# Output projections of seven units in three single-rate passes, with the calls in a new order

**Profiler page.** The page is one execution under the profiler, slowest core; times in us unless marked ns, Lnnn a source line. Parts: engine busy times, 40 slices in busy tenths (PEclk is TensorE's granted clock), DMA queues, the critical chain, the costliest instruction groups (busy, mean ns, idle before and its releaser), DMA issues. The chain is left out here.

```text
span 380.0 us, 9255 instructions; the slowest of 8 cores (377.7 to 380.0 us)
## 1 busy us (share of the span) xinstructions
PE 358.0 (94%) x3422; PEld 314.2 (83%) x3422; DVE 295.9 (78%) x625; ACT 262.3 (69%) x702; POOL 212.9 (56%) x188
## 2 busy tenths in 40 slices
PE   8878899999999999999999999999999989999995
PEld 4545768898999989999998999989878747999895
DVE  3899989889988896996989799698433667667765
ACT  3653775888887887887888697886855144576563
POOL 0367468349454754774674465692040345799754
PEclk9699999999999999999999999999999999999998
DMA  6920130400320140070024007204601049600000
GB/s 185 318 73 3 59 112 0 160 11 3 90 82 2 55 170 3 2 218 8 2 78 149 0 14 237 64 2 143 192 19 39 0 125 300 243 0 3 0 3 28
DMA packets 8684, 30.33 MB, mean 80 GB/s; under 512 B 1920, under 2 KB 2656, under 8 KB 7488
## 3 DMA queue, kind: packets, MB, share of 16 engines
q1 hardware_dynamic: 8352, 29.22, 24.6%
q10 hardware_dynamic: 288, 0.52, 0.4%
HBM read 29.47 MB, written 0.26 MB: 78 GB/s over the span
## 5 line engine op out<-in xcount | busy, mean ns | idle before, releaser
L1365 POOL TENSOR_TENSOR Wl<-W,Wh 128x512 fp32r<-128x512 f32 x48 | 63.2, 1325 | 42.5 <-ACT Wh L962 32.6
L396 PE MATMUL ps<-hh,Wh 128*128 128x256 f32 x192 | 57.0, 318 | 3.0 <-DVE KQ L1500 1.0
L1373 POOL TENSOR_TENSOR U<-Araw,ident 128x512 f16<-128x512 f32 (+1 forms) x32 | 41.0, 1297 | 22.6 <-DVE Araw L1542 22.6
L1017 ACT ACTIVATE XZ<-ps 128x512 f16<-128x512 f32 x80 | 47.2, 601 | 9.3 <-PE ps L473 8.9
L397 PE MATMUL ps<-hh,Wl 128*128 128x256 f32 x192 | 50.5, 285 | 0.0
L1567 DVE TENSOR_TENSOR N<-ps,mlev 128x256 f16<-128x256 f32 x96 | 38.3, 415 | 7.0 <-PE ps L460 6.6
L396 PEld LDWEIGHTS ps<-hh,Wh 128*128 128x128 f32 x192 | 36.9, 192 | 6.5 <-issue 4.8
L1500 DVE SCALAR_TENSOR_TENSOR rawv<-ps,W,rawv 128x255 f32<-128x255 f32 (+2 forms) x96 | 41.6, 474 | 0.8
L401 PE MATMUL ps<-hl,Wh 128*128 128x256 f32 x192 | 38.9, 284 | 0.0
L1025 ACT ACTIVATE Y<-ps 128x512 f32<-128x512 f32 x48 | 28.8, 600 | 13.8 <-PE ps L491 12.6
L397 PEld LDWEIGHTS ps<-hh,Wl 128*128 128x128 f32 x192 | 37.2, 194 | 0.2
(11 more groups left out here) (219 smaller groups left out, 1018.4 us busy)
## 6 DMA issues: line engine op xcount, KB each, us to landing
W<-in_wh SPq DMA_DIRECT2D x7, 1552.0 KB, 9.3
F_rest<-in_fw SPq DMA_DIRECT2D x16, 384.0 KB, 11.2
WO<-in_wo SPq DMA_DIRECT2D x8, 512.0 KB, 3.8
W<-in_fw SPq DMA_DIRECT2D x8, 384.0 KB, 6.4
W<-in_wh SPq DMA_DIRECT2D x1, 1280.0 KB, 9.0
late<-in_wmod_rest SPq DMA_DIRECT2D x1, 1024.0 KB, 5.9
esel<-in_esel SPq DMA_DIRECT2D x1, 528.0 KB, 10.2
On<-in_wmod SPq DMA_DIRECT2D x2, 256.0 KB, 4.4
```

The source lines that it names most:

```text
L396: pe.matmul(out, Wh[s][:, b, h, :], k.hh[:, h, :], start=(h == 0), stop=False)
L1017: ins = act.activation(both, bank(step).rearrange("p (w j b) -> p w j b", w=2, b=b), ACT.Copy)
L1365: pool.tensor_tensor(Wl[s][:], projection_weights(n, step), Wh[s][:].bitcast(fp32), ALU.subtract) \
L1373: pool.tensor_tensor(out[:, 4 * c:4 * c + 4, :], Araw[:, c].rearrange("p b v t -> p (b v) t"), k.ident[:].unsqueeze(1).broadcast_to([P, 4, ...
```

**Old kernel.**

- time, median of 3 runs: 382.71 us (382.14 to 422.86)
- the profiled execution's own time: 381.77 us
- its span on the slowest core: 380.0 us
- TensorE matmul busy: 358.0 us, 94%
- VectorE busy: 295.9 us, 78%
- ScalarE busy: 262.3 us, 69%
- GpSimd busy: 212.9 us, 56%

**Computes.**

```python
def _reference_tuple_inner(x, W_qkv, W_z, W_b, W_a, conv_w, dt_bias, A_log, norm_w, W_out):
    ...
    state, o = jax.lax.scan(step, init, xs)
    out = o.transpose(1, 0, 2, 3, 4).reshape(Bn, Tn, NV, DV)
    out = _rmsnorm(out, norm_w).reshape(Bn, Tn, NV * DV)
    out = out * jax.nn.silu(z)
    y = out @ W_out.T
    return (y, state.reshape(Bn, HK, DK, P * DV), new_conv_buf)
...
x = x + ga * _L0_attn_ref(h, ...)
h = _layernorm(x, axis=-1) * (1 + cb) + sb
x = x + gb * _L0_ffn_ref(h, ...)
```

**Change tried.** For units 0 to 6, ScalarE copies the gated outputs and the output weights rounded into fp32r tiles, GpSimd subtracts to get the remainders, and TensorE makes three fp32r matmuls where it made one in fp32. Unit 7 is projected as before (for it the new helpers return at once). The waits that guard `gated` and the weight buffer `WO` now look to the subtractions. The calls of TensorE, ScalarE, VectorE and GpSimd are ordered anew, the fillers of `keep_busy` too, and the scratch for dynamic DMA is set to 1024 bytes per partition.

```diff
+        gated_h, gated_l = (sb(nm, [P, CHUNKS, PER_UNIT * VPH * P], k.fp32r) for nm in ("gated_h", "gated_l"))
+        WOh, WOl = (sb(nm, [P, PER_UNIT, 2, HID], k.fp32r) for nm in ("WOh", "WOl"))
...
                 if n >= 4:
-                    for c in range(CHUNKS):
-                        sp.wait_ge(projected[c], n - 3)
+                    sp.wait_ge(wo_low, PER_UNIT * (n - 3))
                     load_wo(n - 2)
...
             def project_outputs(n, c, b):
 
-                wait_emptied(pe, f"Ot{c}", n)
+                def add(left, right):
+                    return pe.matmul(yacc[:, c, :], left, right, start=False, stop=True, skip_group_check=True)
+
                 if n == 0:
                     pe.wait_ge(y_zeroed, 1)
-                pe.wait_ge(of(wo_loaded, n), 16 * (n // 2 + 1))
+                if n < UNITS - 1:
+                    pe.wait_ge(gated_low, 2 * n + c + 1)
+                    pe.wait_ge(wo_low, PER_UNIT * n + b + 1)
+                else:
+                    wait_emptied(pe, f"Ot{c}", n)
+                    pe.wait_ge(of(wo_loaded, n), 16 * (n // 2 + 1))
                 for v in range(VPH):
-                    q = 2 * b + v
-                    last = pe.matmul(yacc[:, c, :], gated[:, c, q * P:(q + 1) * P], of(WO, n)[:, b, v, :],
-                                     start=False, stop=True, skip_group_check=True)
+                    rows = slice((2 * b + v) * P, (2 * b + v + 1) * P)
+                    if n < UNITS - 1:
+                        add(gated_h[:, c, rows], WOh[:, b, v, :])
+                        add(gated_h[:, c, rows], WOl[:, b, v, :])
+                        last = add(gated_l[:, c, rows], WOh[:, b, v, :])
+                    else:
+                        last = add(gated[:, c, rows], of(WO, n)[:, b, v, :])
                 if b == PER_UNIT - 1:
                     last.then_inc(projected[c], 1)
...
+            def gated_high_part(n, c):
+                if n == UNITS - 1:
+                    return
+                wait_emptied(act, f"Ot{c}", n)
+                if n:
+                    act.wait_ge(projected[c], n)
+                act.activation(gated_h[:, c, :], gated[:, c, :], ACT.Copy).then_inc(gated_high, 1)
+
+            def wo_high_part(n, b):
+                if n == UNITS - 1:
+                    return
+                act.wait_ge(of(wo_loaded, n), 16 * (n // 2 + 1))
+                if n:
+                    for c in range(CHUNKS):
+                        act.wait_ge(projected[c], n)
+                act.activation(WOh[:, b], of(WO, n)[:, b], ACT.Copy).then_inc(wo_high, 1)
...
+            def gated_low_part(n, c):
+                if n == UNITS - 1:
+                    return
+                pool.wait_ge(gated_high, 2 * n + c + 1)
+                pool.tensor_tensor(gated_l[:, c, :], gated[:, c, :], gated_h[:, c, :], ALU.subtract) \
+                    .then_inc(gated_low, 1)
+
+            def wo_low_part(n, b):
+                if n == UNITS - 1:
+                    return
+                pool.wait_ge(wo_high, PER_UNIT * n + b + 1)
+                pool.tensor_tensor(WOl[:, b], of(WO, n)[:, b], WOh[:, b], ALU.subtract).then_inc(wo_low, 1)
...
                 wait_filled(dve, f"Ot{c}", n)
                 if n:
-                    dve.wait_ge(projected[c], n)
+                    dve.wait_ge(gated_low, 2 * n + c - 1)
                 empties(dve.scalar_tensor_tensor(gated[:, c, :], bank(f"Ot{c}"), k.nw[:, 0:1],
                                                  of(silz, n)[:, c].rearrange("p b v n -> p (b v n)"),
                                                  ALU.mult, ALU.mult), f"Ot{c}")
...
-    nc = bacc.Bacc("TRN2", target_bir_lowering=False)
+    nc = bacc.Bacc("TRN2", target_bir_lowering=False, dynamic_dma_scratch_size=1024)
```

The repeating order of TensorE, in part (the loop over the middle units):

```diff
             for i in range(4, 8):
+                read_state(i - 3, "QS")
+                update(i - 2, 8, 1)
                 read_state(i - 3, "KS")
                 project(i - 1, "q", 1)
+                level(i - 2, 16, 1)
+                turn(i - 1, "Kt")
                 level(i - 2, 16, 0)
-                update(i - 2, 8, 1)
-                turn(i - 1, "Kt")
-                read_state(i - 3, "QS")
-                level(i - 2, 16, 1)
-                project_outputs(i - 4, 0, 1)
+                project_outputs(i - 4, 0, 0)
+                update(i - 2, 16, 1)
                 solve(i - 3, 0, 1)
                 update(i - 2, 16, 0)
-                update(i - 2, 16, 1)
                 project_outputs(i - 4, 1, 0)
+                project_outputs(i - 4, 1, 1)
                 residual(i - 3, 1, 1)
...
                 solve(i - 2, 1, 0)
+                project_outputs(i - 4, 0, 1)
                 update(i - 1, 2, 0)
```

More of the change, by code:

```diff
@@ L237, in attention_phase @@
         gate_step = sem("gate_step")
+        gated_high, gated_low, wo_high, wo_low = (sem(n) for n in ("gated_high", "gated_low", "wo_high", "wo_low"))
         def count(step, n):
@@ L597, in _ @@
             keep_busy(1, "res1_0", 0)
+            project(0, "z0", 0)
+            project(0, "z0", 1)
+            project(0, "v0", 0)
             gram(0, 1)
[L599 to L600 removed]
             project(0, "v0", 1)
+            keep_busy(2, "Xt1", 0)
             project(0, "z1", 0)
@@ L620, in _ @@
             spread_decay(1, 0)
-            keep_busy(3, "Y0_0", 0)
+            keep_busy(1, "Y0_0", 0)
+            level(0, 8, 1)
+            keep_busy(1, "Y0_0", 0)
             level(0, 8, 0)
-            level(0, 8, 1)
+            keep_busy(1, "Y0_0", 0)
             project(1, "q", 0)
@@ L660, in _ @@
             level(1, 2, 0)
+            residual(0, 1, 0)
             turn(1, "V0t")
-            residual(0, 1, 0)
+            update(1, 2, 0)
             update(1, 2, 1)
+            solve(0, 1, 0)
             project(2, "k", 0)
-            update(1, 2, 0)
-            solve(0, 1, 0)
+            level(1, 4, 0)
+            residual(0, 2, 0)
             level(1, 4, 1)
[L668 to L671, removed]
             turn(1, "V1t")
             solve(0, 2, 0)
+            project(2, "k", 1)
+            spread_decay(2, 0)
+            update(1, 4, 1)
             update(1, 4, 0)
+            state(0)
             level(1, 8, 1)
-            spread_decay(2, 0)
-            state(0)
+            project(2, "q", 0)
+            level(1, 8, 0)
+            read_state(0, "KS")
+            project(2, "q", 1)
             update(1, 8, 1)
-            level(1, 8, 0)
-            project(2, "q", 0)
-            read_state(0, "KS")
             update(1, 8, 0)
-            project(2, "q", 1)
+            turn(2, "Kt")
+            read_state(0, "QS")
+            level(1, 16, 1)
+            solve(0, 0, 1)
             level(1, 16, 0)
[L685 to L688, removed]
+            update(1, 16, 1)
+            residual(0, 1, 1)
+            level(1, 32, 1)
+            project(2, "z0", 0)
             update(1, 16, 0)
-            update(1, 16, 1)
-            keep_busy(1, "res1_1", 0)
+            project(2, "z0", 1)
             outputs(0, 0)
-            residual(0, 1, 1)
-            project(2, "z0", 0)
-            project(2, "z0", 1)
             level(1, 32, 0)
-            level(1, 32, 1)
             turn(2, "Kback")
@@ L700, in _ @@
             spread_decay(2, 1)
+            update(1, 32, 0)
             update(1, 32, 1)
-            update(1, 32, 0)
             gram(2, 0)
+            residual(0, 2, 1)
             level(1, 64, 1)
+            level(1, 64, 0)
             gram(2, 1)
-            residual(0, 2, 1)
-            level(1, 64, 0)
             project(2, "v0", 0)
+            update(1, 64, 0)
+            solve(0, 2, 1)
+            update(1, 64, 1)
             project(2, "v0", 1)
-            update(1, 64, 1)
-            solve(0, 2, 1)
             project(2, "z1", 0)
+            solve(1, 0, 0)
             project(2, "z1", 1)
-            update(1, 64, 0)
+            start_inverse(2, 1)
+            start_inverse(2, 0)
             outputs(0, 1)
-            start_inverse(2, 1)
-            solve(1, 0, 0)
-            start_inverse(2, 0)
             project(2, "v1", 0)
+            residual(1, 1, 0)
             project(2, "v1", 1)
+            level(2, 2, 0)
+            level(2, 2, 1)
+            solve(1, 1, 0)
             turn(2, "V0t")
-            level(2, 2, 0)
-            residual(1, 1, 0)
             update(2, 2, 0)
+            turn_outputs(0, 0)
+            update(2, 2, 1)
             project(3, "k", 0)
-            level(2, 2, 1)
-            turn_outputs(0, 0)
-            solve(1, 1, 0)
+            residual(1, 2, 0)
             project(3, "k", 1)
-            update(2, 2, 1)
-            residual(1, 2, 0)
+            level(2, 4, 1)
             level(2, 4, 0)
-            level(2, 4, 1)
             turn(2, "V1t")
+            solve(1, 2, 0)
             turn_outputs(0, 1)
-            solve(1, 2, 0)
             update(2, 4, 0)
-            project_outputs(0, 0, 0)
```

(234 more changed lines are left out.)

387 lines of the change are left out of this document (199 added, 188 removed).

**Forecast.** The prediction took TensorE to bound attention: 382.7 us less 6.2 us saved in output projections plus 1.0 us for waits gave 377.5 us, range 373.5 to 382 us.

**Effect.** Run time went up by 3.9%.

| | before | after |
|---|---|---|
| time, median | 382.6 us | 397.45 us (397.01 to 397.54, 4 runs) |
| ratio to before, 95% interval | | 1.0387 [1.0372, 1.0402] |
| the profiled execution's own time | 381.77 us | 397.01 us |
| its span on the slowest core | 380.0 us | 395.0 us |

The account below looks back on a forecast made before the run.

Parts of the forecast that it names:

- TensorE bounds the stage, so time taken from it moves the end one for one, if its queue stays fed: Attention, about 100 to 304 us: TensorE busy 40.00 of 40.00 us, so removed time moves the end nearly one for one.
- A call saves 0.22 us, 28 calls 6.2 us: Output projections, units 0 to 6: six single-rate passes of 0.12 us replace 0.94 us per call, saving 6.2 us.
- The copies and subtractions fit beside TensorE: Attention: per unit 2.5 us more ScalarE and 5.3 us more GpSimd fit beside TensorE; ScalarE near 90%.
- VectorE gets no new work: Attention: VectorE gets no added work; its gated-tile write must follow GpSimd's subtraction, for which the new order leaves room.
- 1 us for waits that the copies open: Attention: 1 us charged for waits opened by evictions queued behind ScalarE's copies and gated-tile writes held until GpSimd's subtraction.
- In the opening I expect nothing: Opening, where order and fillers change: no change of time expected.
- The strongest way to the other side: Six stages: ScalarE becomes the limit, about 2.5 us lost in each, ending at 391 us; slower by over 2% given 0.07.

**Why the prediction was wrong.**

It forecast 377.5 us and a gain of 5.2; measured were 397.45 us and a loss of 14.9. The main cause has two halves of about equal size. First, two of the new ScalarE copies wait at the head of ScalarE's in-order queue. With both moved a few calls later, and every copy, subtraction and pass kept, the kernel took 389.65 us: 7.8 us of the 14.9. Second, the new order of the calls is slow by itself. With the order alone, all projections in plain fp32 and no copies, the kernel took 389.91 us against 382.1: 7.8 us. State(0) below is TensorE's update of the recurrent state of unit 0, the end of the opening, at 71.4 us before and at 80.0 us after.

Point by point:

- *TensorE bounds the stage, so time taken from it moves the end one for one, if its queue stays fed.* The first half was rightly read (40.00 of 40.00 us busy). The condition behind the "if" is what broke: TensorE idled 4.01 us in the opening, 2.57 us in unit 5's stage and 0.63 us in a middle unit.
- *A call saves 0.22 us, 28 calls 6.2 us.* Mis-sized. An isolated call takes 0.80 us, since the first pass costs 0.20 and not 0.12; the four calls of a unit take 3.12 us of TensorE instead of 3.78, so 0.66 us per unit and 4.6 us in all. Of the 0.66 only 0.31 us reached the length of a unit.
- *The copies and subtractions fit beside TensorE.* The working set 2.5 us of ScalarE against a stretch of 39 us; a unit takes 32.3 us, of which ScalarE was busy for 26.1, so it comes to 88%, near the forecast's 90. In the new order this work fits as a matter of load. The kernel with both copies moved (389.65 us) and the one with fp32 projections and none of this work (389.91 us) take the same time: what the new work costs is what the passes give back. In the old order it did not come out even: there, with the calls that had to move, a unit took 33.26 us instead of 32.33, and why is open.
- *VectorE gets no new work.* It has no new instruction, but its busy time grew from 295.9 to 304.1 us. In the middle units the two mask operations at the start of an inverse now meet more of GpSimd's work and take 2.6 us instead of 1.9, with and without the copies, and TensorE waits 0.63 us for them. With the order alone the unit grew by 33.04 - 32.33 = 0.71 us, and this wait is most of what TensorE idles in it.
- *1 us for waits that the copies open.* This step failed: two of the copies cost 7.8 us, 6.8 more than charged. It was costed by the copies' length, 0.63 us each; what they cost is set by what they wait for. The first waited 4.00 us for a transfer and held the decay steps behind it, the one of unit 5 waited 3.32 us for a projection and held an eviction behind it. Both could be seen in the diff: `wo_high_part(0, 0)` ahead of `take_decays()`, `wo_high_part(5, 0)` ahead of `silu_z(7, 0)`, while `project_outputs(4, 0, 1)` comes late on TensorE.
- *In the opening I expect nothing.* This step failed too: state(0) came 8.6 us late, more than half of the loss. 3.9 us were the first copy. 1.6 us were three casts of identity tiles, 4.30 us of VectorE, put between its products for the first and the second chunk. Some 3 us are left. One part is seen: VectorE waits 2.09 us for a Gram product that now stands behind three projection calls. With the order alone state(0) came at 74.9 us and with copies and passes too, the two stalls taken out, at 76.3. What part of the 1.4 us between them is copies, passes or clock was not separated.
- *The strongest way to the other side* (ScalarE as the limit of every stage) had the direction and a time of 391 us, but a wrong mechanism. It spread ScalarE's 17.7 us of load over six stages. The middle five units lost 1.9 us in all, and with copies, subtractions and passes taken out a unit did not get shorter but longer, 33.04 us against 32.73.

The mechanism of the change has not paid in any form tried. In the old order with three passes the kernel took 388.31 us, 6.2 above the kernel before; in the new order with both copies moved and the three casts taken from between the products it took 387.33 and 387.85 us, 5.5 above.

**What to carry to other kernels.**

Cost a new operation on an in-order engine by what it waits for and by what stands behind it, not by its length: two copies of 0.63 us cost 7.8 us because of where they were put, and moving them a few calls gave it back. A diff that orders a schedule anew is a change of its own and needs its own forecast, from the first chain that it touches; here it lost 7.8 us alone, 3.5 of them in the opening, long before any output is projected. Work with no deadline near (a cast of a constant, a copy for a later unit) belongs into idle time of its engine, behind whatever the next wait of the bounding engine hangs on.

**What the runs showed of the hardware.**

VectorE's casts and mask operations, which have all their operands in SBUF, took longer when GpSimd worked. In the changed kernel the identity cast of 128x1024 takes 0.67 to 0.68 us while GpSimd is idle and 1.39 to 1.53 us beside GpSimd. GpSimd's and VectorE's timelines in the changed kernel:

```profile
195.13 1.30 POOL L1425 TENSOR_TENSOR U<-Araw,ident 128x512 f16<-128x512 f32 x1 [1.18 <-DVE Araw L1631]
196.38 1.48 POOL L1417 TENSOR_TENSOR Wl<-W,Wh 128x512 fp32r<-128x512 f32 x1
197.81 1.20 POOL L1439 TENSOR_TENSOR oscale<-omean,half 128x4 f32<-128x4 f32 x1
```

```profile
195.50 2.63 DVE L1648 TENSOR_TENSOR XZ<-U,m 128x512 f16<-128x512 f16 x2
```

The two mask operations end at 195.50 + 2.63 = 198.13, 0.27 us after GpSimd's second one (197.86): each starts while a GpSimd operation runs and ends 0.27 to 0.28 us after that one. In the kernel before, in the same step, the first of the pair started when 0.17 us of GpSimd's operation was left and took 0.45 us; here it meets 0.93 us of it and takes 1.21. So a shift of 0.8 us between two engines' orders made the same operation 2.7 times as long. The Trainium skill, page "SBUF — State Buffer", section "Who interferes with whom", states the rule: a VectorE operation with two inputs in SBUF and a GpSimd operation that reads SBUF share a port pair, and whichever comes second is blocked until the first finishes. The trace agrees for GpSimd's operations on 512 columns, with 1.50 us for a mask operation that started 0.25 us into a whole subtraction. It does not for one on 4 columns: in the kernel with the order alone a mask operation took 0.42 us, from 260.98 to 261.40 us, inside such a GpSimd operation whose record runs from 260.74 to 261.94 us.

A chain of single-rate passes starts with a slower one. In the changed kernel the first takes 0.20 us of the engine where the following take 0.12, behind fp16 matmuls (182.99 to 183.19 us) and behind fp32 ones of 128 columns (254.50 to 254.70 us), and 0.30 us behind fp32 ones of 256 columns (264.41 to 264.71 us).
